# Value products of two attention units made together in four pieces of the array, with four transposed-probability buffers and four weight ring slots

**Profile.** How to read it: one execution, slowest core, us unless ns; L and a number is a source line. 1 busy time by engine, 2 the same in 40 slices (tenths; PEclk the granted TensorE clock), 3 DMA queues, 4 the chain that set the end, 5 groups by cost and what they waited for, 6 DMA issues and landing times.

```text
span 2654.0 us, 53911 instructions
## 1 busy us (share of the span) xinstructions
PE 2555.1 (96%) x20313; PEld 1545.3 (58%) x20313; DVE 1508.8 (57%) x3448; ACT 1224.6 (46%) x4274; POOL 985.4 (37%) x990
## 2 busy tenths in 40 slices
PE   6999999999999999999999999999999999999998
PEld 3556556655565656666556565666655556566565
DVE  2537556676434646766544464676644456467763
ACT  2335444644343634464433363645533346265462
POOL 0025255564110525555311241654611033255452
PEclk9999999999999999999999999999999999999999
DMA  8010021122201011120220101111112010111111
GB/s 213 1 33 2 22 74 51 42 65 81 69 1 37 2 29 49 37 65 28 65 67 1 37 2 48 41 41 49 42 53 65 1 37 2 53 49 29 49 41 45
DMA packets 156154, 113.81 MB, mean 43 GB/s; under 512 B 30804, under 2 KB 153464, under 8 KB 155768
## 3 DMA queue, kind: packets, MB, share of 16 engines
q1 hardware_dynamic: 151440, 110.04, 14.3%
q10 hardware_dynamic: 4456, 0.29, 0.2%
HBM read 101.87 MB, written 8.42 MB: 42 GB/s over the span
## 4 chain that ended last, share of the span: by engine, by line
PE 84%; DVE 10%; issue 2%; ACT 2%; POOL 1%; ACTq 1%; DVEq 0%
PE bank L1409 11%; PE bank L1426 6%; PE bank L1046 6%; PE bank L1132 5%; PE bank L1302 4%; PE bank L1295 4%; PE bank L1314 4%; PE bank L1323 4%; PE bank L1349 3%; PE bank L1415 3%; PE bank L1108 2%; PE bank L1149 2%; PE bank L1275 2%; PE bank L1167 2%; PE bank L1286 2%
## 5 line engine op out<-in xcount | busy, mean ns | idle before, releaser
L1912 POOL TENSOR_TENSOR Ebuf<-Ebuf,row_rcp 128x512 f32<-128x512 f32 (+1 forms) x328 | 347.4, 1065 | 842.2 <-DVE row_rcp L1735 841.1
L1514 ACT ACTIVATE Ebuf<-bank,minus_max 128x64 f32<-128x64 f32 x1312 | 392.4, 333 | 30.4 <-DVE minus_max L1719 29.9
L1719 DVE TENSOR_REDUCE minus_max<-bank 128x8 f32<-128x512 f32 (+1 forms) x328 | 220.2, 675 | 172.6 <-PE bank L1121 87.5
L1514 ACT ACTIVATION_READ_ACCUMULATOR Ebuf<-bank,minus_max 128x1 f32 x1312 | 296.9, 226 | 0.0
L1523 ACT ACTIVATE PT<-bank 128x512 f32<-128x512 f32 (+1 forms) x328 | 193.0, 601 | 140.5 <-PE bank L1132 139.1
L1132 PE MATMUL bank<-ident,Ebuf 128*128 128x128 f32 x1296 | 201.1, 282 | 9.5 <-POOL Ebuf L1912 9.0
L1132 PEld LDWEIGHTS bank<-ident,Ebuf 128*128 128x128 f32 x1296 | 146.3, 143 | 66.8 <-issue 41.3
L1409 PE MATMUL bank<-xs_b,w_ring 128*128 128x512 f32 (+1 forms) x384 | 169.9, 605 | 2.2 <-DVE xs_b L1805 2.1
L1409 PE MATMUL bank<-xs_a,w_ring 128*128 128x512 f32 (+1 forms) x384 | 169.8, 604 | 2.0 <-POOL w_ring L1960 1.8
L1507 ACT ACTIVATE Ebuf<-Ebuf 128x512 f32<-128x512 f32 x160 | 101.9, 637 | 143.9 <-DVE Ebuf L1724 142.4
L1724 DVE TENSOR_TENSOR Ebuf<-bank,minus_max 128x512 f32<-128x512 f32 x160 | 110.7, 692 | 16.9 <-DVE minus_max L1719 0.5
(11 more groups left out here) (325 smaller groups left out, 5450.1 us busy)
## 6 DMA issues: line engine op xcount, KB each, us to landing
w_ring<-differences SPq DMA_DIRECT2D x70, 384.0 KB, 3.5
w_ring<-in_L_W SPq DMA_DIRECT2D x64, 256.0 KB, 2.9
w_ring<-in_L_l_gate SPq DMA_DIRECT2D x80, 128.0 KB, 3.3
w_ring<-in_L_l_up SPq DMA_DIRECT2D x80, 128.0 KB, 3.1
w_ring<-in_L_l_down SPq DMA_DIRECT2D x80, 128.0 KB, 3.1
differences<-w_ring SPq DMA_DIRECT2D x10, 384.0 KB, 2.9
arena_a<-in_x SPq DMA_DIRECT2D x4, 512.0 KB
arena_b<-in_x SPq DMA_DIRECT2D x4, 512.0 KB
```

What stands on the lines that cost most here:

```text
L1514: last = A(Ebuf[:, u % UNITS, cell], bank(token)[:, cell], ACT.Exp, bias=minus_max[:, u % UNITS, c:c + 1], accum_out=row_sum[:, u % UNITS, ...
L1719: V.reduce_max(minus_max[:, u % UNITS, 0:g], cells(bank(token)[:, 0:g * S]), AX_X, negate=True).then_inc(maxed, 1)
L1912: G_.tensor_tensor(v, v, row_rcp[:, n % 3, 0:g].unsqueeze(2).broadcast_to([P, g, S]), ALU.mult).then_inc(probs_ready, 1)
```

**Old kernel.**

| what | before |
|---|---|
| time, median of 3 runs (lowest to highest) | 2657.88 us (2651.94 to 2666.95) |
| the profiled execution: its span on the core (no other time of it is listed) | 2654.0 us |
| TensorE matmuls busy | 2555.1 us, 96% |
| VectorE, ScalarE, GpSimd busy | 1508.8, 1224.6, 985.4 us |
| chain that ended last, share of TensorE | 84% |
| DMA, mean | 43 GB/s |
| granted TensorE clock, mean | 0.993 of full speed |

**Task.**

```python
def layer1(x):
    q, k, v = heads(layernorm(x) @ Wq), heads(ctx @ Wk), heads(ctx @ Wv)      # 16 heads of 64
    attn = softmax(where(media_mask, q @ k.T, -inf))
    x = x + tanh(attn_gate) * ((attn @ v) @ Wo)
    return x + tanh(ff_gate) * (gelu(layernorm(x) @ W1) @ W2)

def layer2(x):                                                              # and layer3
    q, k, v = rotary(where(vm, rms(x) @ v_qkv, rms(x) @ l_qkv))               # 16 heads of 16
    ctx_self = causal_softmax(q @ k.T / 4) @ v
    x = x + where(vm, ctx_self @ v_dense, ctx_self @ l_dense)
    cq, (ck, cv) = rms(x) @ cq_w, split(ctx @ ckv_w)                          # 16 heads of 8
    x = x + (softmax(cq @ ck.T / sqrt(8)) @ cv) @ cdense_w
    return x + where(vm, ffn_v(rms(x)), ffn_l(rms(x)))
```

**Modification.** Layer 1's value product of two neighbouring units is issued as one step, at the odd unit: 32 matmuls, in which the odd unit's halves of partitions are swapped between input and output, so that the four quarters of the array are used in turn; it writes two banks, two VectorE copies follow, and the rows of the odd units' output weights are loaded swapped. The cross attention's product of two units is issued as one step of 16 matmuls that go round the four column blocks. `PT` has four buffers in place of two, the weight ring four slots in place of five, and the scheduler's steps, costs, dependencies and bank rules follow. All engines' orders, banks and filler counts are computed anew from that.

```diff
@@ -36,8 +36,9 @@
 RSQRT_UNIT = 1.5 ** (1 / 7)
 RSQRT_SEED = float(0x5F3759DF - (1 << 30) - 3843802)
-SLOTS = 5
+SLOTS = 4
 UNITS = 4
+PTS = 4
 BANKS = 8
...
@@ -77,13 +78,15 @@
         steps += [(at + 2.6 * e, "l1k", j), (at + 2.6 * e + 0.9, "l1q", j), (at + 5.5 + 4.0 * e, "l1v", j),
                   (at + 5.4 + 0.01 * e, "scores", key), (at + 8.0 + 3.5 * e, "prob", key), (at + 13.5 + 7.0 * e, "trans", key),
-                  (at + 15.1 + 7.0 * e, "pv", key), (at + 25.9 + 8.7 * e, "wo", j)]
+                  (at + 25.9 + 8.7 * e, "wo", j)]
+        if e:
+            steps.append((at + 22.1, "pv", key))
     end = 8.7 * JT
     steps = [step for step in steps if step[0] < end + 2.0]
     done = {step[1:] for step in steps}
     for j in range(JT):
         for k, (when, step) in enumerate(((0.5, ("trans", ("l1", 1, j))), (2.0, ("pv", ("l1", 1, j))), (5.0, ("wo", j)))):
-            if step not in done:
+            if step not in done and (step[0] != "pv" or j % 2):
                 steps.append((end + when + 0.1 * j, *step))
...
@@ -125,8 +128,9 @@
             at += 3.0
         steps += [(at + c * i, "scores", ("cross", n, i)), (at + c * (i + 1.1), "prob", ("cross", n, i)),
-                  (at + c * (i + 1.6), "trans", ("cross", n, i)),
-                  (at + c * (i + 2.5), "pv", ("cross", n, i))]
+                  (at + c * (i + 1.6), "trans", ("cross", n, i))]
+        if i % 2:
+            steps.append((at + c * (i + 2.5), "pv", ("cross", n, i)))
         if i in (1, 3):
...
@@ -226,9 +230,7 @@
         return chain(("PE", 0.25), ("ACT", 0.4)) if kind == "l0" else chain(("PE", 0.5), ("ACT", 0.55))
     if step == "pv":
-        if kind == "cross" and where[0][2] % 2 == 0:
-            return chain(("PE", 0.4))
-        return chain(("PE", {"l1": 1.05, "self": 0.4, "cross": 0.4}[kind]), ("DVE", {"l1": 0.65, "self": 0.4, "cross": 0.25}[kind]))
+        return chain(("PE", {"l1": 1.35, "self": 0.4, "cross": 0.75}[kind]), ("DVE", {"l1": 1.3, "self": 0.4, "cross": 0.25}[kind]))
     if step == "squares":
...
@@ -288,9 +290,12 @@
         key = where[0]
         if step == "pv":
+            first = ("trans", (*key[:2], key[2] - 1))
             if key[0] == "l1":
-                return of(None, ("trans", key), ("l1v", key[2] | 1)) + of("PE", ("wo", key[2] - 2))
-            return of(None, ("trans", key), ("v", key[1], 1) if key[0] == "self" else ("values", key[1], key[2] // 2))
+                return of(None, first, ("trans", key), ("l1v", key[2])) + of("PE", ("wo", key[2] - 2))
+            if key[0] == "cross":
+                return of(None, first, ("trans", key), ("values", key[1], key[2] // 2))
+            return of(None, ("trans", key), ("v", key[1], 1))
         if step in ("trans", "prob"):
...
@@ -325,7 +330,7 @@
             "l1k": of(None, ("ctx",)) + (of("PE", ("scores", ("l1", 1, (last - 4) | 1))) if last is not None and last > 3 else []),
             "l1v": of("PE", ("l0pv", 1)) + (of("PE", ("pv", ("l1", 1, last // 2 * 2 - 3))) if last is not None and last > 3 else []),
-            "l1q": of(None, ("spread", 1, 0), ("l1k", last)), "wo": of(None, ("pv", ("l1", 1, last))), "res1": of(None, ("wo", JT - 1)),
+            "l1q": of(None, ("spread", 1, 0), ("l1k", last)), "wo": of(None, ("pv", ("l1", 1, (last or 0) | 1))), "res1": of(None, ("wo", JT - 1)),
             "zero_s": of("PE", ("wo", JT - 1)), "res2": of(None, ("w2", NF - 1)), "l1h": of(None, ("spread", 2, 0)) + of("PE", ("w2", (last or 0) - 3)),
...
@@ -348,6 +353,17 @@
 PAIRED = ("l1", "self", "cross")
+TOGETHER = ("l1", "cross")
+
+
+def product(key):
+
+    return (*key[:2], key[2] | 1) if key[0] in TOGETHER else key
+
+
+def begins_pair(key):
+
+    return key[0] in TOGETHER and key[2] % 2 == 0
...
@@ -442,11 +460,13 @@
             return banks(1 + both)
         if step == "trans":
-            if len(probs) > 1 and not used(probs[-2]):
+            if transposed and begins_pair(transposed[-1][2]) and (s, turn, key) != (*transposed[-1][:2], product(transposed[-1][2])):
+                return None
+            if len(transposed) >= PTS and not used(transposed[-PTS]):
                 return None
             return banks(1)
         if step == "pv":
-            return 0.0 if key[0] == "cross" and key[2] % 2 else banks(1)
+            return banks(2 if key[0] == "l1" else 1)
         if step == "squares":
...
@@ -475,10 +495,10 @@
         if step == "trans":
             t = number[token]
-            if t < 2:
+            if t < PTS:
                 return 0.0
-            unit = transposed[t - 2]
-            return end[("pv", *unit) if unit[2][0] != "l0" else ("l0pv", *unit[:2], 1), "PE"]
+            unit = transposed[t - PTS]
+            return end[("pv", *unit[:2], product(unit[2])) if unit[2][0] != "l0" else ("l0pv", *unit[:2], 1), "PE"]
         return 0.0
...
@@ -677,7 +695,7 @@
     parity_bf = sb("parity_bf", [P, P], BF16)
     Ebuf = sb("Ebuf", [P, UNITS, T])
-    PT = sb("PT", [P, 2, T])
+    PT = sb("PT", [P, PTS, T])
     sq = sb("sq", [P, DT, T])
...
@@ -989,7 +1007,7 @@
                 for e in range(2):
                     rows = a["L1_Wo"].rearrange("(j t e d) n -> t e d j n", t=2, e=2, d=L1_HD)[t, e]
-                    resident(1, w_o[64 * t:64 * t + 64, e:JT:2, :], rows)
+                    resident(1, w_o[64 * (t ^ e):64 * (t ^ e) + 64, e:JT:2, :], rows)
             for token in ORDER["SP"][:SLOTS]:
...
@@ -1134,20 +1152,24 @@
             def values(s, turn, key):
                 st, t = streams[s], TRANS[s, turn, key]
-                probs = PT[:, t % 2, :]
-                o = bank(("pv", s, turn, key))
-                if key[0] != "cross" or key[2] % 2 == 0:
-                    fill(("pv", s, turn, key))
+                probs = PT[:, t % PTS, :]
+                o = fill(("pv", s, turn, key))
+                if key[0] in TOGETHER:
+                    both = (PT[:, TRANS[s, turn, (*key[:2], key[2] - 1)] % PTS, :], probs)
                 pe.wait_ge(pt_ready, t + 1)
                 if key[0] == "l1":
                     i = key[2]
-                    pe.wait_ge(*l1_v_ready[s].at(turn, i // 2 * 2 + 2))
+                    other = ("pv", s, turn, (*key[:2], i - 1))
+                    if HELD[other] is not None:
+                        pe.wait_ge(*emptied(HELD[other]))
+                    pe.wait_ge(*l1_v_ready[s].at(turn, i + 1))
                     for n in range(G):
-                        for e in range(2):
-                            rows = slice(64 * e, 64 * e + 64)
-                            last = mm(o[rows, n * S:(n + 1) * S], st.l1_v[rows, i // 2 % 2, n, i % 2, :],
-                                      probs[rows, n * S:(n + 1) * S], start=True, stop=True)
+                        for e, to in enumerate((bank(other), o)):
+                            for half in range(2):
+                                rows, cols = (slice(64 * h, 64 * h + 64) for h in (half, half ^ e))
+                                last = mm(to[cols, n * S:(n + 1) * S], st.l1_v[rows, i // 2 % 2, n, e, :],
+                                          both[e][rows, n * S:(n + 1) * S], start=True, stop=True)
                 if key[0] == "self":
...
@@ -1159,13 +1181,15 @@
                 if key[0] == "cross":
                     n, i = key[1:]
-                    p, r8 = i // 2, i % 2
+                    p = i // 2
                     pe.wait_ge(*vc_ready[s].at(turn, 4 * (n - 2) + p + 1))
                     for r in range(2):
-                        for c in range(4):
-                            at = 64 * r8 + 32 * (c // 2)
-                            last = mm(o[at:at + 32, r * S:(r + 1) * S], st.v_cross[:, p % 2, r, 4 * r8 + c, :],
-                                      probs[:, c * P + r * S:c * P + (r + 1) * S], start=(c % 2 == 0), stop=(c % 2 == 1))
+                        for f in range(2):
+                            for r8 in range(2):
+                                for half in range(2):
+                                    c, at = 2 * half + f, 64 * r8 + 32 * half
+                                    last = mm(o[at:at + 32, r * S:(r + 1) * S], st.v_cross[:, p % 2, r, 4 * r8 + c, :],
+                                              both[r8][:, c * P + r * S:c * P + (r + 1) * S], start=(f == 0), stop=(f == 1))
                 last.then_inc(pv_done, 1)
...
@@ -1518,9 +1542,9 @@
                     t = TRANS[s, turn, key]
                     act.wait_ge(pt_full, t + 1)
-                    if t >= 2:
-                        act.wait_ge(*pt_freed(TRANS_AT[t - 2]))
-                    A(PT[:, t % 2, 0:width(key) * S], bank(token)[:, 0:width(key) * S], ACT.Copy).then_inc(pt_ready, 1)
+                    if t >= PTS:
+                        act.wait_ge(*pt_freed(TRANS_AT[t - PTS]))
+                    A(PT[:, t % PTS, 0:width(key) * S], bank(token)[:, 0:width(key) * S], ACT.Copy).then_inc(pt_ready, 1)
                 if step == "l0pv":
...
@@ -1816,11 +1840,11 @@
```

(25 more changed lines are left out.)

**Outcome.** Run time went down by 1.6%.

The changed kernel takes 2615.45 us (median of four runs, 2612.91 to 2616.86) against 2657.5 us (median of four runs of the kernel before); the ratio is 0.9843, 95% interval 0.9819 to 0.9866. That is 42 us, or 1.6%, less. The profiled execution took 2616.32 us, with a span of 2614.5 us.

A forecast was written before the change was run, and what follows sets the result against it. TensorE was taken to bound the kernel almost everywhere. From 2658 us, 54 us of saving were taken off and 11 us for pairing added, giving 2615 us, with a range of 2580 to 2648 us.

The forecast's parts named there:

- TensorE bounds the kernel: Whole kernel: TensorE busy for 96% of the span, its matmuls making 84% of the chain that ended last.
- layer 1's products would reach the rate of its scores: Layer 1's value products: 2048 records fall from 73.0 to 37.2 us, as its four-quarter scores take, sparing 35.8 us.
- the cross group was to fall by 29.0 us: Cross attention's value products: from 83.4 us to the 54.4 us of the self values over four column blocks.
- the step that took the same 84% of both layers' time to the end: End of the chain: of 64.8 us spared on TensorE in both layers, 54 us would come off the time.
- the cost of pairing: Paired value products: waits for the odd unit's transposition and copy, two banks and VectorE copies take back some 11 us.
- the buffers: Transposed probabilities: a fourth buffer lets transpositions run ahead, sparing part of TensorE's 10.7 us wait for copies.

**Why the time was forecast right, and several of its terms were not.**

The forecast was 2615 us, and 2615.45 us were measured. The main cause is layer 1's pair: with the four buffers and ring slots alone the kernel took 2648.8 us, and with layer 1's value products made by pairs in four quarters besides, and cross attention left as it was, 2622.6 us. That is 26.2 of the 42 us. The buffers and slots gave 8.6 us, and cross attention's pair, put on the buffers in the same way, 6.1 us. The three make 40.9 us of the 42.0 measured. Each of these kernels has a static order of its own, so some of each part may be that order; in one and the same order, putting layer 1's matmuls back to two quarters alone cost 16.7 us. The clock blurs cross attention's part: added to layer 1's pair it brought 7.2 us (2622.6 to 2615.45), but with a mean granted clock that was lower, 0.987 to 0.990 against 0.992 to 0.994, and up to some 10 us more may be hidden there (an estimate; the clock is taken up in the last section).

**Right: TensorE bounds the kernel, and layer 1's products would reach the rate of its scores.** The scores of layer 1, which go through four quarters already, took 37.2 us, and the prediction took that as the pattern for the value products; these now take 37.2 us.

**Mis-sized: the cross group was to fall by 29.0 us, to the 54.4 us of the self values; it fell by 40.4 us, to 43.0.** The prediction put the whole difference down to the four pieces. There are more effects than that one. With the pairs kept, but each unit's matmuls issued one unit after the other over its own two pieces, the value groups of layer 1 and cross attention stood at 61.0 and 60.4 us: 12.0 and 23.0 us come with making two units in one step, 23.8 and 17.4 us with going round the four pieces inside it. The timeline gives the reason. Two single layer-1 units held TensorE for 2 x 1.08 = 2.16 us, a pair that goes unit by unit for 1.84, one that goes round the four for 1.10; two single cross units for 1.20, a pair unit by unit for 0.87, round the four for 0.58. So one step in place of two is worth about 0.33 us in either layer (2.16 - 1.84, 1.20 - 0.87). Some 0.15 us of it is the step itself: two layer-1 units that stood side by side in the kernel before, in the same two quarters, took 2.01 us and not 2.16. The rest comes from the second unit's use of the other two pieces: by the starts of single records in the trace, its first one in the pair that goes unit by unit comes 0.17 us (layer 1) and 0.18 us (cross attention) before the last one of the first unit. The self values, whose 54.4 us were the pattern for cross attention, already go round four column blocks, but most of them are single steps of 16 records of 0.38 us each, while two that stand side by side take 0.62 and not 0.76 us; so they pay the price of the step nearly every time. The scores of layer 1 were a fit pattern, because they already go by pairs.

A page of the Trainium skill bears on this: "TensorEngine Tiling (Array Packing)", section "Tiling Modes", says that a change of tiling mode, as opposed to a change of tile, drains the engine, and that different tiles work independently. The trace agrees with the second: the same 64 records of a layer-1 pair take 1.84 us unit by unit and 1.10 us when they go round the four quarters. It is in line with the first: from a layer-1 unit's last record to a row of another shape it is 0.15 us, to a second unit of the same shape 0.05. That this is the drain was not tried by itself.

**Wrong: the step that took the same 84% of both layers' time to the end.** The prediction multiplied all that TensorE was to be spared by TensorE's share of the chain that ended last. By the timeline layer 1 frees 32 x (2.16 - 1.10) = 34 us. Cross attention frees 64 x (1.20 - 0.58) = 40 us if no two units had stood side by side, and 35.4 us by its group's busy times against the kernel with buffers and slots alone. Of these 26.2 and 6.1 us reach the end, each layer's pair added by itself to that kernel. Cross attention's stretches have filler and waits for the softmax and the norms already, and a shorter product there makes more of them: with its pair alone 124 filler matmuls stand ahead of its transpositions, value products and output projections, with the buffers alone 88. Filler and idle time take 15.7 us of the 35.4, and some 12 us are lost to other groups of TensorE that took longer, which is left open. Busy times by stretch of the kernel before (us; PE, PEld, DVE, ACT, POOL; clock, DMA share, GB/s): 500 to 600 us holds cross attention of one stream, 700 to 800 us layer 1.

```profile
500.00:600.00 100.00, 95.15 (x705) 59.40 (x704) 69.86 (x157) 52.08 (x199) 60.28 (x64) 1.00 0.21 59
700.00:800.00 100.00, 100.00 (x971) 59.11 (x972) 43.93 (x92) 39.54 (x122) 13.40 (x14) 0.98 0.11 33
```

The same stretches, of the filler's line alone (PE, PEld):

```profile
500.00:600.00 100.00, 4.90 (x18) 1.68 (x18) 1.00 0.21 59
700.00:800.00 100.00, 0.00 (x0) 0.00 (x0) 0.98 0.11 33
```

In layer 1's stretch TensorE is busy all the time and has no filler: what is taken from it there comes off the end. In cross attention's it idles 4.85 us in 100 and fills 4.90 more, so a tenth of its time is waiting for others. Of the 385 filler matmuls of the kernel before, 97 stand ahead of cross attention's transpositions and value products and none ahead of layer 1's. The average over the span hid that difference; it could have been read before.

**Wrong in its mechanism: the cost of pairing.** It was put at 11 us without a row behind the figure, for waits of the pair's product for the second unit's copy and of the output projections for the two VectorE copies, beside the 16% that were held to lie off the chain. Those waits did not come: the wait of cross products for their transposed copies fell from 10.7 to 1.1 us, and layer 1's output projections wait for no copy in the trace. TensorE's idle time did grow by 17.3 us and its filler by 9.3, but of that 8.2 us are waits for the norms' small chains on VectorE (33.2 us before, 41.4 now) and 4.0 us a single wait for a load, the one time that four ring slots did not suffice. For the rest no wait of the pair itself was found.

**Not foreseen: the buffers.** They were counted for no more than a part of a 10.7 us wait, and that wait stayed with buffers alone (10.5 us); the 8.6 us came in another way, with 10.7 us less of TensorE's busy time, 5.2 us of it in the cross group, where 14 pairs and 3 threes of units stood side by side in place of 8 pairs. That the sum came out within half a microsecond is luck: the errors cancel (too little freed in cross attention, too much of it taken to the end, nothing for the buffers, a pairing cost that was other idle time), and the changed kernel's lower clock may have added some us of its own.

**What to carry to other kernels.**

Small matmuls gain from using all pieces of the array in turn, and again from standing beside matmuls of the same shape, most where those use the other pieces: count the steps at which the shape changes, not only the matmuls. Before a saving on the busiest engine is taken to the end, look at the stretch where it falls: one without filler or idle time pays nearly in full, one where the engine is waiting elsewhere pays a small part. A neighbour line is a good pattern for a rate only if it is issued in steps of the same length.

**What the runs showed of the hardware that was not expected.**

A step of small matmuls among others of another shape costs about 0.15 us beyond its matmuls, by the starts of the rows: 2 x 1.08 against 2.01 us for two layer-1 units side by side, 2 x 0.38 against 0.62 us for two self units. Where the second unit uses other pieces of the array than the first, another 0.17 to 0.18 us are saved, because the two overlap where they meet.

The granted clock moves the time at this size. Four runs of one kernel (layer 1 on two pieces) took 2625.59, 2630.73, 2633.53 and 2634.84 us at mean granted clocks of 0.993, 0.990, 0.988 and 0.989. The changed kernel's four runs were granted 0.987 to 0.990, those with cross attention on two pieces 0.992 to 0.993, in the same static order. Of the two levels, 1.2 and 2.4 GHz, the lower one held for 2.6% of the span at a mean of 0.987 and for 1.4% at 0.993. A stretch that has it is 20 to 40 us, where the changed kernel (first row; clock, DMA share and GB/s last) was granted 0.74, and so was the kernel with both layers' pairs on two pieces (second row):

```profile
20.00:40.00 20.00, 12.92 (x76) 6.69 (x76) 2.45 (x7) 7.32 (x15) 0.00 (x0) 0.74 1.15 266
20.00:40.00 20.00, 13.23 (x78) 6.82 (x78) 2.45 (x7) 7.46 (x16) 0.00 (x0) 0.74 1.15 269
```

TensorE was busy for 3.40 of the 20 us ahead of it in both, and in the kernel before too, which was granted 1.00 there. The four runs above differ by 9.25 us over four to five thousandths, about 2 us a thousandth, so some 10 us of what the four column blocks save may be hidden in the changed kernel's clock (an estimate). The shorter products are not the whole reason for that clock: over the first 275 us, ahead of the first cross product, the changed kernel and the one with cross attention on two pieces do the same work in the same order, and yet their mean clocks there were 0.957 and 0.981. That is 6.6 of the 15.7 us that (1 - clock) x span differs by over the whole execution. For the rest the reason is left open.
